# Self-attention products laid out member first, kernel tables moved, experts' buffers in PSUM

## The diff under test

Keys, score products and their sums get the layout (member, head, head); three of the four score parts are summed by TensorE, and the fourth by VectorE with halving adds. Three of the four groups of tables go ahead of the projection and the qkv products, the fourth behind the score sums, and ScalarE's copies of them with them. 36 idle matmuls run at the start, 16 instead of 28 while the last heads are gathered. Key products, spectrum and weight rounding change places, the loads of the transform's tables come earlier, and two of four query copies go to VectorE. For the 32 experts the gate's and the product's buffers (`esg`, `hw`) lie in PSUM, and ScalarE and VectorE take a unit's steps in another order.

```diff
-        WARM_GATHER = 28
+        WARM_START, WARM_GATHER = 36, 16
...
+        esg_of = lambda n: esg[:, n % 2, :] if n < 4 else bank(WEIGHT_BANK[n % 3])[:, T:2 * T]
+        hw_of = lambda n: hw[:, n % 2, :] if n < 4 else bank(n % 3)[:, 0:T]
...
-            q4 = qkvh[t][:, 8 * half:8 * half + 8, 0:HD].unsqueeze(2).broadcast_to([P, 8, H, HD])
-            k4 = qkvh[t][:, :, HD:2 * HD].unsqueeze(1).broadcast_to([P, 8, H, HD])
-            return prod[:, n, :].rearrange("p (h g d) -> p h g d", h=8, g=H), q4, k4
+            q4 = qkvh[t][:, 8 * half:8 * half + 8, 0:HD].rearrange("p h d -> p d h").unsqueeze(3).broadcast_to([P, HD, 8, H])
+            k4 = qkvh[t][:, :, HD:2 * HD].unsqueeze(2).broadcast_to([P, HD, 8, H])
+            return prod[:, n, :].rearrange("p (d h g) -> p d h g", d=HD, h=8), q4, k4
...
+            pe.wait_ge(S("stacks_set"), 2)
+            for _ in range(WARM_START):
+                nc.tensor.matmul(bank(7)[:, 0:T], qst[:, 0, 0:P], qst[:, 1, :], start=True, stop=True)
...
+            pe.wait_ge(S("powers"), 2)
+            kernel_blocks(0)
+            pe.wait_ge(S("o_staged"), H + 2)
+            kernel_blocks(1)
+            for k in range(2):
+                pe.wait_ge(S("aT"), k + 1)
+                for t in range(TT):
+                    last = nc.tensor.matmul(bank(t)[:, 0:D], zT[:, k, t * P:(t + 1) * P], wo[:, k, :],
+                                            start=(k == 0), stop=(k == 1))
+                    if k == 1:
+                        last.then_inc(S("projected"), 1)
+                if k == 0:
+                    keep_warm(2, WARM_GATHER)
+            kernel_blocks(2)
+            pe.wait_ge(S("Kd_kept"), 4)
...
-                by_d = prod[:, n, :].rearrange("p (a d) -> p a d", d=HD)
-                pe.wait_ge(S("attn_step"), n // 2 + 1)
+                pe.wait_ge(S("attn_step"), n + 1)
                 for d in range(HD):
-                    last = nc.tensor.matmul(bank(0)[:, n // 2 * P:(n // 2 + 1) * P], ident[:, :], by_d[:, :, d],
+                    last = nc.tensor.matmul(bank(0)[:, n * P:(n + 1) * P], ident[:, :], prod[:, n, d * P:(d + 1) * P],
                                             start=(d == 0), stop=(d == HD - 1))
                 last.then_inc(S("attn_pe"), 1)
...
-            pe.wait_ge(S("powers"), 2)
-            kernel_blocks(0)
-            score_sum(0)
-            kernel_blocks(1)
-            score_sum(2)
-            kernel_blocks(2)
+            for n in range(3):
+                score_sum(n)
             kernel_blocks(3)
-            value_sum(0)
-            pe.wait_ge(S("Kd_kept"), 8)
-            pe.wait_ge(S("wints"), 2)
+            pe.wait_ge(S("wints"), 1)
             for n in range(2):
+                if n == 1:
+                    pe.wait_ge(S("Kd_kept"), 8)
                 for k in range(2):
                     b = 4 + 2 * n + k
                     for i, r in enumerate(FR):
                         last = nc.tensor.transpose(bank(b).bitcast(BF16)[:, i * P:i * P + r],
                                                    wint[0:r, n, i, k * P:(k + 1) * P], identb[0:r, 0:r])
                     last.then_inc(S("wT_full"), 1)
-            turn_values(0)
-            value_sum(2)
+            value_sum(0)
+            pe.wait_ge(S("wints"), 2)
             for m in range(2):
                 pe.wait_ge(S("wT_kept"), m + 1)
                 for i, r in enumerate(FR):
                     last = nc.tensor.transpose(bank(4 + m).bitcast(BF16)[0:r, i * P:(i + 1) * P],
                                                wdint[:, m, i * P:i * P + r], identb[:, :])
                 last.then_inc(S("wT_full"), 1)
+            turn_values(0)
+            pe.wait_ge(S("wT_kept"), 4)
+            pe.wait_ge(S("keys2_in"), 16 * 6)
+            second_keys(0, (6, 7))
+            value_sum(2)
             turn_values(1)
 
             pe.wait_ge(S("self_in"), 16 * 5)
             project(zT, wout, D, 0, 0, "projected", "attn_out")
             pe.wait_ge(S("wT_kept"), 6)
...
+            second_keys(2, (6, 7))
+            pe.wait_ge(S("K_in"), 16)
+            for k in range(2):
+                for t in range(TT):
+                    last = nc.tensor.transpose(bank(2)[:, k * D + t * P:k * D + (t + 1) * P], Kn[:, t, k * P:(k + 1) * P],
+                                               ident[:, :])
+            last.then_inc(S("Kf_full"), 1)
 
 
             features("ffn_q", 3)
...
-            second_keys(2, (6, 7))
+            pe.wait_ge(S("dft_in"), 32)
             pe.wait_ge(S("k1_kept"), 6)
-            second_keys(3, (6, 7))
-            pe.wait_ge(S("K_in"), 16)
+            spectrum(Kt, "Kf_full")
             pe.wait_ge(S("hf_ready"), 6)
-            for k in range(2):
-                for t in range(TT):
-                    last = nc.tensor.transpose(bank(5)[:, k * D + t * P:k * D + (t + 1) * P], Kn[:, t, k * P:(k + 1) * P],
-                                               ident[:, :])
-            last.then_inc(S("Kf_full"), 1)
+            second_keys(3, (4, 5))
...
-            pe.wait_ge(S("dft_in"), 32)
-            pe.wait_ge(S("Kf_kept"), 1)
-            pe.wait_ge(S("k1_kept"), CH)
-            spectrum(Kt, "Kf_full")
...
+            keep_blocks(0)
+            keep_blocks(1)
             ln_sqrt(act, "ln1")
             keep_features(act, zT, 6, "ln1")
+            keep_blocks(2)
...
             round_rows(rows_of[0:12])
-            keep_blocks(0)
+            act.wait_ge(S("w_rounded"), 1)
+            nc.scalar.activation(flat_w(wint), flat_w(wraw), ACT.Identity, bias=rnd[:, 1:2]).then_inc(S("wints"), 1)
+            act.wait_ge(S("sc_ready"), 1)
+            nc.scalar.activation(sc[:, :, :], sc[:, :, :], ACT.Exp, scale=HD ** -0.5).then_inc(S("sc_exp"), 1)
+            keep_blocks(3)
+            act.wait_ge(S("w_scales"), 2)
             round_rows(rows_of[12:14])
             act.wait_ge(S("w_rounded"), 2)
-            nc.scalar.activation(flat_w(wint), flat_w(wraw), ACT.Identity, bias=rnd[:, 1:2]).then_inc(S("wints"), 1)
-            keep_blocks(1)
             nc.scalar.activation(wdint[:, :, :], wdraw[:, :, :], ACT.Identity, bias=rnd[:, 1:2]).then_inc(S("wints"), 1)
-            act.wait_ge(S("sc_ready"), 1)
-            nc.scalar.activation(sc[:, :, :], sc[:, :, :], ACT.Exp, scale=HD ** -0.5).then_inc(S("sc_exp"), 1)
-            keep_blocks(2)
-            keep_blocks(3)
...
-            for h in range(4):
+            for h in range(2):
                 hs = slice(32 * h, 32 * h + 32)
                 last = nc.scalar.copy(q1[h][hs, :], bank(5)[hs, 0:T])
...
             for n in range(E + 4):
-                if n >= 1:
+                if 1 <= n < 4:
                     high_h(n - 1)
                 if n == 2:
                     copy(wT[0:2 * E, :], bank(7)[0:2 * E, 0:T], [("wT_t", 1)], "wT_ready")
                 act.wait_ge(S("unit_full"), n + 1)
                 if n >= 2:
                     act.wait_ge(S("unit_ready"), n - 1)
-                nc.scalar.activation(esg[:, n % 2, :], bank(n % 3)[:, 0:T], ACT.Silu).then_inc(S("unit_silu"), 1)
+                nc.scalar.activation(esg_of(n), bank(n % 3)[:, 0:T], ACT.Silu).then_inc(S("unit_silu"), 1)
+                if n >= 4:
+                    high_h(n - 1)
...
-            absmax(small[:, 6:12], wraw[:, 1])
-            link(absmax(small[:, 12:14], wdraw[:, :, :]))
-            link(ts(small[:, 0:14], small[:, 0:14], 1 / QMAX, None, ALU.mult))
-            link(nc.vector.reciprocal(small[:, 16:30], small[:, 0:14]))
-            nc.vector.sem_inc(S("w_scales"), 1)
+            link(absmax(small[:, 6:12], wraw[:, 1]))
+
+            def scale_rows(a, b):
+
+                link(ts(small[:, a:b], small[:, a:b], 1 / QMAX, None, ALU.mult))
+                link(nc.vector.reciprocal(small[:, 16 + a:16 + b], small[:, a:b]))
+                nc.vector.sem_inc(S("w_scales"), 1)
+
+            scale_rows(0, 12)
...
-                    last = tt(qkv[:, t, c * 384:(c + 1) * 384], bank(2 * t + c)[:, 0:384], bqkv[:, c * 384:(c + 1) * 384], ALU.add)
+                    frm, bias = (v.rearrange("p (h e) -> p h e", e=3 * HD)
+                                 for v in (bank(2 * t + c)[:, 0:384], bqkv[:, c * 384:(c + 1) * 384]))
+                    of = slice(8 * c, 8 * c + 8)
+                    for e in (0, 2):
+                        es = slice(e * HD, (e + 1) * HD)
+                        tt(qkvh[t][:, of, es], frm[:, :, es], bias[:, :, es], ALU.add)
+                    es = slice(HD, 2 * HD)
+                    turned = lambda v: v[:, :, es].rearrange("p g d -> p d g")
+                    last = tt(qkvh[t][:, :, HD + 8 * c:HD + 8 * c + 8], turned(frm), turned(bias), ALU.add)
...
-            def by_vector(n):
-
-                link(tt(*score_products(n), ALU.mult))
-                link(nc.vector.tensor_reduce(sc[:, n // 2, 128:256], prod[:, n, :].rearrange("p (a d) -> p a d", d=HD),
-                                             AX, ALU.add))
```

(135 more changed lines are left out.)

## The computation

```python
# L0_attn: within one token the 16 heads attend to each other
qkv = (x @ W_qkv + b_qkv).reshape(B, S, 16, 3 * 16)
q, k, v = qkv[..., :16], qkv[..., 16:32], qkv[..., 32:]
scores = einsum('bshd,bsgd->bshg', q, k) / sqrt(16)
context = einsum('bshg,bsgd->bshd', softmax(scores), v).reshape(B, S, 256)
x = x + context @ W_out + b_out
...
# L0_ffn: weights and activations rounded to 8 bits, scales from row maxima
# L1_xattn: K = 2 * einsum('dn,dnl->dl', dC, exp(dtA * l)).real, used as a convolution by FFT
...
# L1_ffn: 32 experts and a shared part
h = silu(min(g, 7)) * clip(u, -7, 7);  ye = h @ down_proj[e].T
```

## Baseline

| | before |
|---|---|
| time, median of 3 runs | 722.43 us (721.83 to 725.36) |
| profiled execution: its time, its span | 720.23 us, 718.4 us |
| TensorE matmul / weight load, busy | 600.2 us (84%) / 420.7 us (59%) |
| VectorE, ScalarE, GpSimd, busy | 495.4, 379.5, 226.4 us |
| 322 to 332 us: TensorE, VectorE busy of 10.0 | 10.00, 9.71 |
| 332 to 342 us: TensorE, VectorE busy of 10.0 | 10.00, 2.98 |
| 342 to 352 us: TensorE, VectorE busy of 10.0 | 9.68, 9.64 |
| 650 to 718 us: TensorE, GpSimd, VectorE busy of 68.0 | 63.73, 60.89, 48.09 |

### Its profile

How to read it: one execution, slowest core, us unless ns; L and a number is a source line. 1 busy time by engine, 2 the same in 40 slices (tenths; PEclk the granted TensorE clock), 3 DMA queues, 4 the chain that set the end, 5 groups by cost and what they waited for, 6 DMA issues and landing times.

```text
span 718.4 us, 11017 instructions
## 1 busy us (share of the span) xinstructions
PE 600.2 (84%) x3875; PEld 420.7 (59%) x3880; DVE 495.4 (69%) x970; ACT 379.5 (53%) x654; POOL 226.4 (32%) x204
## 2 busy tenths in 40 slices
PE   4988899999999998699988946658803888889997
PEld 1355566666666565579834322226503667679997
DVE  2435778888887784285974799999399373557775
ACT  1424566666665566253355767662733323646663
POOL 7031440899900000000000003441040001169995
PEclk9999999999999999999999987777955999999999
DMA  8579236566656342460175000000000398000000
GB/s 231 86 113 121 30 38 73 62 73 71 73 59 72 50 127 55 129 205 1 16 196 174 1 0 0 0 1 0 1 0 0 115 428 364 0 1 1 1 2 16
DMA packets 33042, 53.74 MB, mean 75 GB/s; under 512 B 11870, under 2 KB 26946, under 8 KB 30794
## 3 DMA queue, kind: packets, MB, share of 16 engines
q1 hardware_dynamic: 32924, 53.01, 33.6%
q10 hardware_dynamic: 64, 0.03, 0.0%
HBM read 37.01 MB, written 1.10 MB: 53 GB/s over the span
## 4 chain that ended last, share of the span: by engine, by line
PE 47%; DVE 31%; ACT 6%; SPq 5%; issue 5%; DMA 4%; DVEq 1%; POOL 0%; ACTq 0%; POOLq 0%
PE PS L643 9%; PE PS L635 8%; PE PS L660 8%; DVE y L1777 5%; DVE EB L1819 5%; PE PS L921 3%; DMA qst<-rows 3%; DVE euc L1965 2%; DVE h_part L1947 2%; PE PS L801 2%; PE PS L932 2%; DVE hw L1966 2%; ACT h_part L1153 2%; SPq L373 2%; PE PS L620 2%
## 5 line engine op out<-in xcount | busy, mean ns | idle before, releaser
L1144 ACT ACTIVATE prob<-PS 128x512 f32<-128x512 f32 x256 | 139.0, 595 | 75.2 <-PE PS L643 74.6
L1561 DVE TENSOR_REDUCE mxp<-PS 128x1 f32<-128x1024 f32 x128 | 150.6, 1219 | 37.6 <-PE PS L635 37.1
L643 PEld LDWEIGHTS PS<-qst,kst 128*128 128x128 f32 x512 | 74.2, 188 | 42.5 <-ACT prob L1144 31.9
L643 PE MATMUL PS<-qst,kst 128*128 128x256 f32 x512 | 91.9, 300 | 6.6 <-ACT prob L1144 3.5
L635 PE MATMUL PS<-kst,qst 128*128 128x512 f32 x256 | 74.3, 411 | 3.7 <-DVE mxp L1561 2.4
L1503 POOL TENSOR_TENSOR AM<-AM,EB 128x4096 f32<-128x4096 f32 x4 | 35.4, 8860 | 123.8 <-ACT EB L1272 123.8
L660 PE MATMUL PS<-prob,vst 128*17 128x256 f32 x1024 | 67.7, 382 | 0.9 <-ACT prob L1144 0.9
L1051 PE MATMUL PS<-z_part,gu_part 128*128 128x256 f32 x432 | 60.4, 291 | 1.8 <-POOL gu_part L1513 1.6
L1051 PEld LDWEIGHTS PS<-z_part,gu_part 128*128 128x128 f32 x432 | 54.9, 194 | 2.5 <-POOL gu_part L1513 1.4
L1777 DVE MAX8 y<-Asc 128x8 f32<-128x128 f32 x256 | 50.9, 276 | 4.9 <-ACT Asc L1247 4.8
L635 PEld LDWEIGHTS PS<-kst,qst 128*128 128x128 f32 x256 | 42.8, 190 | 17.8 <-DVE mxp L1561 6.8
(11 more groups left out here) (372 smaller groups left out, 1061.9 us busy)
## 6 DMA issues: line engine op xcount, KB each, us to landing
kst<-k_hi SPq DMA_DIRECT2D x32, 256.0 KB, 6.6
gup<-in_gupT_dram SPq DMA_DIRECT2D x4, 2048.0 KB, 23.8
kst<-k_lo SPq DMA_DIRECT2D x16, 256.0 KB, 8.5
down<-in_downT_dram SPq DMA_DIRECT2D x4, 1024.0 KB, 25.5
ctxT<-in_ctxT_dram SPq DMA_DIRECT2D x6, 512.0 KB, 6.4
ctxn<-in_ctx_dram SPq DMA_DIRECT2D x1, 3072.0 KB, 16.1
opart<-ostage SPq DMA_DIRECT2D x128, 16.0 KB, 2.2
ctxT<-in_ctxT_dram SPq DMA_DIRECT2D x1, 2048.0 KB, 8.0
```

What stands on the lines that cost most here:

```text
L643: last = nc.tensor.matmul(bank(4 + j % 2)[:, u * T:(u + 1) * T], kst[:, h // 2 % STACKS, (2 * j + u) * P:(2 * j + u + 1) * P], qst[:, h % ...
L1144: nc.scalar.activation(prob[:, i % BUFS, :], bank(4 + i % 2), ACT.Exp, scale=HD ** -0.5)\
L1561: nc.vector.reduce_max(mxp[:, n, s:s + 1], PS[:, 2 * (s % 2):2 * (s % 2) + 2, :].rearrange("p a b -> p (a b)"), AX).then_inc(S("s_free"), 1)
```

## Measured

The edit saved 0.68% of the run time.

| | before | after |
|---|---|---|
| time, median (range) | 722.76 us (720.86 to 726.14) | 717.96 us (714.36 to 721.43) |
| after / before | | 0.9932, 95% interval 0.991 to 0.9954 |
| profiled execution: its time, its span | 720.23, 718.4 us | 716.96, 715.2 us |

The account below looks back on a forecast made before the run. The prediction took TensorE's queue to bound the rebuilt stretch from qkv products to score maxima; 7.3 us there plus 1.5 us in the feed-forward, query and `wo` parts gave 722.4 - 8.8 = 713.6 us, range 709.5 to 718.0.

Parts of the forecast that it names:

- The chain: From qkv products to score maxima: TensorE's 21.8 us queue becomes 13.8 us, about 0.7 us given back, 7.3 us gained.
- VectorE's part: In the self-attention scores: three more products and one folding end at about the same time as TensorE's three contiguous sums.
- everything behind "only moves forward": Behind the score maxima, value products included: still VectorE's chain, which only moves forward, keeping the 7.3 us.
- the spectrum moves for free: Feed-forward and query part: spectrum and last keys leave the gaps before the down product, within the 1.5 us gain.
- Query copies and the context attention's output product (`wo`): Feed-forward and query part: two of four 0.37 us copies go to VectorE; with `wo` after no idle gap, 1.5 us.
- The experts: Experts' loop: no change, as 19 matmuls fill about 2.37 us and units already start every 2.32 us.
- The rival: Experts' loop: reordered ScalarE and VectorE in PSUM stretch units from 2.32 to 2.70 us, +12.2 us, 726 us; slower: 0.03.
- The idle matmuls at the start: Kernel start: they shorten a stretch in which the DMA queue is the limit, gaining nothing.

## Review

### Why the forecast had the right direction and nearly twice the size

The main cause of the gain is shown. Before, TensorE worked through tables, score sum, tables, score sum, 21.8 us, with VectorE waiting 6.2 us for the last sum. After, only three sums of 11.34 us in all stand there, and from the qkv products to the first value product it took 23.80 us instead of 31.02. Either half of the change put back takes that away: with the old layout put back alone, three strided sums took 21.16 us, that stretch 33.14 and the kernel 727.5 us; with the tables put back alone, tables and sums filled TensorE for 22.6 us, the stretch took 33.29 and the kernel 727.8. Both are slower than the kernel before (by 0.58% and 0.47%): in both TensorE sums three parts where it summed two, the second has one group of tables more ahead of the last sum, and both keep the loss told next.

That neither half could pay by itself is not shown, because the old split, two parts on TensorE, was never run with one half alone. By an estimate from the rows of the kernel before it would have paid. The second product for TensorE ended at 327.06 us, so without the tables a strided sum behind it would end at about 334.2 us. With the tables but contiguous sums TensorE would be through at about 331.7 us (2 x (3.75 + 3.78) = 15.1 us from 316.66 on). In fact the last sum ended at 338.48 us and VectorE's own part at 332.28.

- **The chain, 7.3 us forecast, was right.** From the qkv products to the first value product the kernel became 7.2 us faster. VectorE's part, forecast to end with the sums, did so (328.15 and 328.01 us).
- **The step that failed: everything behind "only moves forward", and the spectrum moves for free.** The forecast let the spectrum "leave the gaps before the down product" and counted that as a gain. In fact it had stood behind the down product, in the gap before the second queries, where it kept TensorE busy while VectorE normalised, and the change moved it ahead of that product. Without it TensorE idled for 3.26 us, the granted clock stood at 0.50 (1.2 GHz) behind that where it had been 1.00, and the query products took 2.07 instead of 1.13 us, the first pair of score products 2.05 instead of 1.10. From the transposes ahead of the queries to the first weighing it took 36.18 us, 3.05 more than before. 14 idle matmuls in the gap brought that to 32.6 us, 0.55 below the kernel before, in each of three kernels.
- **The same at the first value sum.** Before, 7.29 us of tables ran right up to it. Now it followed 2.01 us of idling and took 6.68 us instead of 3.84, with the clock at 0.50. 1.7 us of that reached the output product: from the first value product to it the kernel took 16.84 us after and 15.14 before, and 15.1 in the three kernels in which the sum kept its pace (two with idle matmuls ahead of it, one without).
- **Query copies and the context attention's output product (`wo`), 1.5 us forecast, were near.** The wait ahead of the first scores fell from 1.58 to 1.00 us, the stretch from the self-attention's output product to the transposes by 0.55 us, and that from the heads' loop to the qkv products by 0.67, where the second half of the `wo` product took 1.03 us instead of 2.08; together 1.8.
- **The experts, forecast at nothing, were right.** From the first unit of their loop to the end it took 95.3 us before and 95.4 after, though GpSimd, busy for 69.6 of the 70 us from 640 to 710 us before, was busy for 58.0 of them after: GpSimd was not the limit. The rival, that the reordered engines stretch a unit to 2.70 us, did not come; units start 2.2 to 2.3 us apart.
- **The idle matmuls at the start, forecast at nothing, were right**: without them the ratio to the kernel before was 0.9934, with them 0.9932.

That 717.96 us still fell inside the range, which ends at 718.0, is luck: the forecast had no term for the clock.

What stays open is the size over the whole time. The stretches say that the two idle times cost about 5 us (1.7 + 3.6); the medians of the three kernels with filled gaps stand at 0.9897 to 0.9904 of the kernel before, against 0.9932, about 2.4 us better, and their intervals overlap that of the kernel after. Stretches with unchanged code differ by more than that from trace to trace: the heads' loop ended between 292.0 and 297.3 us, and the stretch ahead of the experts' loop took 33.0 to 36.0 us, in part because its first product took 7.17 us in four traces and 8.86 in four. That the clock falls and returns is shown; that filling the gaps makes the kernel faster is likely and not settled.

### What to carry to other kernels

When TensorE is one engine of a chain, add up its rows in the order in which its queue runs them: work that nobody there waits for, and reads with a step, lengthen the chain alike. Here, with three sums on TensorE, either of the two put back took the whole gain away. Before filler work is moved away from a gap, read what runs right behind the gap: if that is TensorE work on the critical path, count it at up to half clock, or leave idle matmuls in the filler's place. Judge such a repair by the stretch, since the time of the whole kernel can hide it. And an engine that is busy all the time need not be the limit: GpSimd was busy so in the experts' loop, and making it faster gained nothing.

### What the runs showed of the hardware

A sum whose matmuls read their moving operand with a step of 16 float32 values took 7.05 to 7.15 us for 32 instructions, with neighbours 3.78 to 3.84 at full clock. With the clock at 0.50 for most of it a value sum, which reads neighbours too, took 6.68 us, while the strided sums showed no slower pace: one instruction took 394 ns in the median and 465 at most, both in the kernel before, at a clock of 1.00, and with the old layout put back, where the clock was 0.50 from 322 to 324 us. At 0.50 both sorts got through 11 instructions in 2.00 us (value sum 338 to 340 us, strided sum 322 to 324). So at full clock the strided sum was bound by its reading and not by the clock. The Trainium skill, "SBUF — State Buffer", section "Specifications (TRN2)", says that memory lines are 16 bytes long and that each access that crosses to a new one pays; these rows agree with that and give the price for TensorE at full clock, a factor of 1.9.

The same idle time did not always have the same effect: after 2.01 us the value sum took 6.68 us in one trace, 6.46 after 2.02 in another, 3.84 after 2.01 in a third, and 5.40 and 5.46 after 1.69. The first feed-forward product behind the convolution, behind the same idle times of 1.5 and 0.95 us in all eight traces, took 7.17 us in four and 8.86 in four. The Trainium skill, "TensorE: Matmul & The Clock Gate", section "HAM oscillation — how this bites in real kernels", tells how waits between bursts of matmuls throw TensorE back to the low clock; the gap of 3.26 us, with the clock at 0.50 behind it, agrees with that. Its rule on how long a gap may be would have let the shorter ones pass, and there the measurement decides: behind 2.01 us the clock was 0.50.

GpSimd's splits of the experts' weights went from 1465 to 1301 ns and from 917 to 741 when the gate and the product, which VectorE works on beside them, came to lie in PSUM and its steps were reordered. Which of the two did it was not tried.
